# The attention context in 20 rows of a head instead of 32, its turned form in fewer PSUM banks, and the FFN weights turned inside the unit loop

### What is the reference?

```python
h = tok(x, W, b)                                  # [4, 3136, 192]
probs = softmax(q @ k.T / 4 + bias)               # per head
ctx = probs @ v                                   # per head, 16 columns
h = h + ctx                                       # heads side by side: 192
x0 = layernorm(h)
x1 = gelu((quant(x0) @ round(w1).T) * scales + b1)
out = h + (quant(x1) @ round(w2).T) * scales + b2
```

### What was edited?

A head's context has 20 rows in the scratch instead of 32, so a group has 80 instead of 128. The store becomes four DMAs, one for each head, which take 20 of its 32 partitions; the load of a unit stays one DMA. The transposes take 80 rows, and a unit's turned context takes two PSUM banks (two sub-tiles of 240 columns in each) instead of four. The weights' turned form gets banks of its own, and both the transposes of the weights and ScalarE's copies of them move from behind the loop to the place after unit 8. The loop over the units, which had a hardware loop for units 2 to 25, is written out for all 28.

```diff
+CW = 20
...
-            sp.sem_inc(ctx_out, 16)
+            sp.sem_inc(ctx_out, 16 * GROUP)
...
-                sp.dma_start(ctx_d[g, :, bass.ds(b * TOKENS + it * TILE, TILE)], ctx_sb[:]).then_inc(ctx_out, 16)
+                for h in range(GROUP):
+                    sp.dma_start(ctx_d[g, h * CW:(h + 1) * CW, bass.ds(b * TOKENS + it * TILE, TILE)],
+                                 ctx_sb[32 * h:32 * h + CW, :]).then_inc(ctx_out, 16)
...
-        cx = sb("cx", [128, 2, GROUPS, TILE], FP32)
+        cx = sb("cx", [GROUP * CW, 2, GROUPS, TILE], FP32)
...
-        def units(eng, first, body, second=lambda: None, third=lambda: None):
-
+        TURN_AT = 8
+
+        def units(eng, first, body, second=lambda: None, third=lambda: None, turning=lambda: None):
 
             first()
-            body(0, 0)
-            second()
-            body(1, 1)
-            third()
-            with eng.Fori(1, UNITS // 2 - 1) as t:
-                for p in (0, 1):
-                    body(2 * t + p, p)
-            body(UNITS - 2, 0)
-            body(UNITS - 1, 1)
+            for u in range(UNITS):
+                body(u, u % 2)
+                if u == 0:
+                    second()
+                if u == 1:
+                    third()
+                if u == TURN_AT:
+                    turning()
...
-            c_ps = part.enter_context(nc.psum_tensor("c_ps", [128, 2, SUBS, 512], FP32))
-            w1t_ps = c_ps[:, 0, 0:2, :].bitcast(BF16)
-            w2t_ps = c_ps[:, 0, 2:4, :].bitcast(BF16)
+            c_ps = part.enter_context(nc.psum_tensor("c_ps", [128, 2, SUBS // 2, 512], FP32))
+            w1t_ps = part.enter_context(nc.psum_tensor("w1t_ps", [128, 2, 1024], BF16))
+            w2t_ps = part.enter_context(nc.psum_tensor("w2t_ps", [128, 2, 1024], BF16))
...
-                            mm = nc.tensor.transpose(c_ps[0:SUB, p, s, g * 128:(g + 1) * 128], cx[:, p, g, s * SUB:(s + 1) * SUB], ident[:])
+                            at = (s % 2 * GROUPS + g) * GROUP * CW
+                            mm = nc.tensor.transpose(c_ps[0:SUB, p, s // 2, at:at + GROUP * CW], cx[:, p, g, s * SUB:(s + 1) * SUB],
+                                                     ident[0:GROUP * CW, 0:GROUP * CW])
                     mm.then_inc(S["c_ready"], 1)
...
-                units(pe, nothing, body)
-
-                pe.wait_ge(ident_cast, 1)
-                pe.wait_ge(link, 6)
-                pe.wait_ge(S["att_done"], UNITS)
+                def turning():
+                    pe.wait_ge(ident_cast, 1)
+                    pe.wait_ge(link, 6)
...
-                    c = c_ps[0:SUB, p, :, :].rearrange("q s (h w) -> q s h w", w=32)
+                    c = c_ps[0:SUB, p, :, 0:2 * HEADS * CW].rearrange("q a (h w) -> q a h w", w=CW)
...
-                units(act, first, body, second=rounded_weights)
+                def turning():
+                    act.wait_ge(w_turned, 1)
+                    nc.scalar.copy(w1t[:], w1t_ps[0:KC, :, 0:FFN]).then_inc(w_copied, 1)
+                    act.wait_ge(w_turned, 2)
+                    nc.scalar.copy(w2t[:].rearrange("p (a b) d -> p a (b d)", a=2), w2t_ps[:, :, 0:HALF * HIDDEN]).then_inc(w_copied, 1)
+
+                units(act, first, body, second=rounded_weights, turning=turning)
...
-    ctx_d = nc.dram_tensor("ctx_scratch", [GROUPS, 128, ALL], FP32).ap()
+    ctx_d = nc.dram_tensor("ctx_scratch", [GROUPS, GROUP * CW, ALL], FP32).ap()
```

More of the change, by code:

```diff
@@ L801, in _ @@
             groups(sp, lambda: shift_load(0, 0, 0), body)
-            sp.wait_ge(ctx_out, 16 * GROUPS * BATCH * TILES + 16)
+            sp.wait_ge(ctx_out, 16 * GROUP * (GROUPS * BATCH * TILES + 1))
         @block.tensor
@@ L912, in context @@
                 act.wait_ge(pv_done, n * STEPS + ((it + 1) * CHUNKS + PB))
-                act.wait_ge(ctx_out, n * (16 * TILES) + (it * 16 + 16))
+                act.wait_ge(ctx_out, n * (16 * GROUP * TILES) + (it + 1) * 16 * GROUP)
                 nc.scalar.copy(ctx_sb[:], o_ps[:, 0:TILE]).then_inc(o_copied, 1)
@@ L1134, in body @@
                         for g in range(GROUPS):
-                            mm = nc.tensor.transpose(c_ps[0:SUB, p, s, g * 128:(g + 1) * 128], cx[:, p, g, s * SUB:(s + 1) * SUB], ident[:])
+                            at = (s % 2 * GROUPS + g) * GROUP * CW
+                            mm = nc.tensor.transpose(c_ps[0:SUB, p, s // 2, at:at + GROUP * CW], cx[:, p, g, s * SUB:(s + 1) * SUB],
+                                                     ident[0:GROUP * CW, 0:GROUP * CW])
                     mm.then_inc(S["c_ready"], 1)
-                units(pe, nothing, body)
-                pe.wait_ge(ident_cast, 1)
-                pe.wait_ge(link, 6)
-                pe.wait_ge(S["att_done"], UNITS)
-                for c in range(2):
-                    for m in range(MT):
[L1145 to L1151, removed]
+                def turning():
+                    pe.wait_ge(ident_cast, 1)
+                    pe.wait_ge(link, 6)
+                    for c in range(2):
+                        for m in range(MT):
+                            mm = nc.tensor.transpose(w1t_ps[0:KC, c, m * 128:(m + 1) * 128], w1q[:, m, c * KC:(c + 1) * KC], ident_b[:])
+                    mm.then_inc(w_turned, 1)
+                    for m in range(MT):
+                        for c in range(2):
+                            at = (m % HALF) * HIDDEN + c * KC
+                            mm = nc.tensor.transpose(w2t_ps[:, m // HALF, at:at + KC], w2q[:, c, m * 128:(m + 1) * 128], ident_b[0:KC, 0:KC])
+                    mm.then_inc(w_turned, 1)
+                units(pe, nothing, body, turning=turning)
             @block.vector
@@ L1188, in context @@
                 def context(u, p):
-                    c = c_ps[0:SUB, p, :, :].rearrange("q s (h w) -> q s h w", w=32)
+                    c = c_ps[0:SUB, p, :, 0:2 * HEADS * CW].rearrange("q a (h w) -> q a h w", w=CW)
                     dve.wait_ge(S["c_ready"], u + 1)
-                    nc.vector.reciprocal(rec[:, p, :, :], c[:, :, 0:HEADS, HEAD_DIM]).then_inc(S["rec_done"], 1)
+                    nc.vector.reciprocal(rec[:, p, :, :].rearrange("q (a b) h -> q a (b h)", a=2), c[:, :, :, HEAD_DIM]).then_inc(S["rec_done"], 1)
                     dve.wait_ge(S["rec_done"], u + 1)
@@ L1195, in context @@
                         dve.wait_ge(S["h2_done"], u - 1)
-                    nc.vector.tensor_tensor(att[:, p, :, :].rearrange("q s (h w) -> q s h w", w=HEAD_DIM), c[:, :, 0:HEADS, 0:HEAD_DIM],
-                                            rec[:, p, :, :].unsqueeze(3).to_broadcast([SUB, SUBS, HEADS, HEAD_DIM]),
-                                            ALU.mult).then_inc(S["att_done"], 1)
+                    nc.vector.tensor_tensor(att[:, p, :, :].rearrange("q (a b) (h w) -> q a (b h) w", a=2, w=HEAD_DIM), c[:, :, :, 0:HEAD_DIM],
+                                            rec[:, p, :, :].rearrange("q (a b) h -> q a (b h)", a=2).unsqueeze(3)
+                                            .to_broadcast([SUB, 2, 2 * HEADS, HEAD_DIM]), ALU.mult).then_inc(S["att_done"], 1)
                 def statistics(u, p):
```

### Where does the old version spend its time?

One profiled execution on the slowest core, in us unless ns is written; L12 is line 12 of the kernel. 1 busy time (PEld: TensorE's weight loads), 2 busy tenths in 40 slices (PEclk: granted clock), 3 DMA queues, 4 the chain that ended last, 5 costly groups with the idle time before them and its releaser, 6 DMA issues. The chain is left out here.

```text
span 5465.4 us, 110097 instructions
## 1 busy us (share of the span) xinstructions
PE 5202.0 (95%) x44960; PEld 2137.4 (39%) x44960; DVE 5005.0 (92%) x9733; ACT 4033.4 (74%) x4877; POOL 202.1 (4%) x157
## 2 busy tenths in 40 slices
PE   8787999999999999999999999999999999999667
PEld 5453333333333333333333333333333333332345
DVE  4698999999999999999999999999999999992388
ACT  3233777777787777777777777877877777778469
POOL 2111000000000000000000000000000000000222
PEclk8998999999999999999999999999999999999778
DMA  5576003003003003011030030030030000000531
GB/s 153 166 188 129 15 7 46 7 5 48 5 6 47 6 5 48 5 25 28 7 46 6 5 48 5 6 46 7 5 48 5 7 5 6 5 7 5 152 101 49
DMA packets 196836, 206.25 MB, mean 38 GB/s; under 512 B 59375, under 2 KB 174706, under 8 KB 196270
## 3 DMA queue, kind: packets, MB, share of 16 engines
q1 hardware_dynamic: 192754, 189.67, 16.6%
q10 hardware_dynamic: 3584, 9.64, 0.6%
HBM read 119.39 MB, written 79.23 MB: 36 GB/s over the span
## 5 line engine op out<-in xcount | busy, mean ns | idle before, releaser
L941 DVE TENSOR_REDUCE tile_max<-s_ps 128x1 f32<-128x512 f32 (+1 forms) x8092 | 4344.3, 613 | 76.3 <-PE s_ps L818 69.6
L923 ACT ACTIVATE P<-st_ps 128x896 f32<-128x896 f32 x4200 | 3623.6, 914 | 948.7 <-PE st_ps L828 946.5
L828 PE MATMUL st_ps<-A,B 64*128 64x448 bf16 x16800 | 2114.3, 349 | 6.7 <-ACT P L923 0.2
L837 PE MATMUL o_ps<-P,V 128*17 128x448 f32 x16800 | 1986.9, 545 | 4.8 <-ACT P L923 4.8
L818 PE MATMUL s_ps<-B,A 63*128 63x512 bf16 (+1 forms) x8092 | 1727.0, 356 | 52.9 <-DVE tile_max L941 32.5
L818 PEld LDWEIGHTS s_ps<-B,A 63*128 63x128 bf16 x8092 | 573.2, 93 | 1751.3 <-DVE tile_max L941 1506.4
L828 PEld LDWEIGHTS st_ps<-A,B 64*128 64x128 bf16 x16800 | 1021.5, 94 | 470.4 <-ACT P L923 172.6
L837 PEld LDWEIGHTS o_ps<-P,V 128*17 128x17 f32 x16800 | 278.0, 95 | 665.7 <-issue 649.4
L1283 POOL TENSOR_TENSOR h<-h,att 112x768 f32 (+1 forms) x28 | 50.6, 1808 | 4699.1 <-DVE att L1196 4680.5
L513 DVE TENSOR_REDUCE tile_max<-s_ps 128x1 f32<-128x448 f32 x308 | 174.7, 616 | 43.4 <-PE s_ps L381 43.4
L1192 DVE RECIPROCAL rec<-c_ps 112x48 f32<-112x48 f32 x28 | 12.7, 454 | 195.9 <-PE c_ps L1135 193.0
(11 more groups left out here) (122 smaller groups left out, 1512.9 us busy)
## 6 DMA issues: line engine op xcount, KB each, us to landing
qk_scratch<-parts SPq DMA_DIRECT2D x84, 336.0 KB, 2.2
B<-qk_scratch SPq DMA_DIRECT2D x288, 98.0 KB, 8.7
A<-qk_scratch SPq DMA_DIRECT2D x288, 98.0 KB, 7.8
ctx_scratch<-ctx_sb SPq DMA_DIRECT2D x84, 224.0 KB, 1.9
cx<-ctx_scratch SPq DMA_DIRECT2D x28, 672.0 KB, 5.5
v_scratch<-v_sb SPq DMA_DIRECT2D x28, 357.0 KB, 3.6
V<-v_scratch SPq DMA_DIRECT2D x12, 816.0 KB, 14.2
pe_sb<-in_pe SPq DMA_DIRECT2D x28, 336.0 KB, 4.7
```

The costliest lines, as they stand in the source:

```text
L828: return nc.tensor.matmul(st_ps[:, r, e, 0:TILE], B[g][at, r, s, k * CHUNK:(k + 1) * CHUNK], A[g][at, r, s, it * TILE:(it + 1) * TILE], st ...
L837: mm = nc.tensor.matmul(o_ps[32 * h:32 * h + VW, 0:TILE], V[g][:, k, h, :], P[:, (g + step) % PB, h // 2, h % 2, :], start=(k == 0), stop= ...
L923: nc.scalar.activation(P[:, (g + step) % PB, r, :, :], st_ps[:, r, :, 0:TILE], ACT.Exp).then_inc(p_done, 1)
L941: nc.vector.reduce_max(tile_max[p][:, e, r, k - PORTIONS[p][0], m:m + 1], s_ps[:, bk, 0:width], axis=AX.X).then_inc(s_read, 1)
```

### What were the times without the change?

| what | us |
|---|---|
| time, median of 3 runs (5450.77 to 5468.8) | 5459.32 |
| time of the profiled execution | 5467.3 |
| its span | 5465.4 |
| last store of the context issued (one DMA, 0.33 to issue) | at 5108.28 |
| first of the FFN phase's DMA issues | at 5110.60 |
| first transpose of the context | at 5118.06 |
| weights' transposes, TensorE busy (0.84 and 0.98) | from 5234.89 |
| first FFN instruction on VectorE (L1356) | at 5243.09 |

### What did the forecast say?

The prediction took transfers to bound the FFN-head loop, with VectorE's 3.49 us round the next limit. Gains of 17 and 2 us less losses of 1 and 2 gave about 16 us: 5443 us, range 5431 to 5456.

### Did it help?

Change in run time: -0.19%.

The kernel took 5450.25 us in the median of 20 runs against 5460.15 us before: a ratio of 0.9981, with a 95% interval from 0.9974 to 0.9987, which is 9.9 us with a range of about 7 to 14. The profiled executions take part in this spread: the runs of the kernel after went from 5440 to 5457 us, those of before from 5442 to 5472, and the two profiles that stand beside each other here are a short one of after (span 5440.3) and a long one of before (5465.4). So the change is read from the stages, each with a second profile of the same kernel.

A forecast was written before the change was run, and what follows sets the result against it.

The forecast's parts named there:

- The loop at the head of the FFN phase is bound by its loads: 28-unit loop at the FFN phase's head: transfers bind it; about 0.6 us less for each unit, 17 us in all.
- three quarters of the bytes take three quarters of the time: FFN-head loop: a unit's loads fall from 1008 to 756 KB, taking 3.1 us at the same rate.
- VectorE's round of 3.49 us becomes the limit: FFN-head loop: with loads at 3.1 us a unit, VectorE's 3.49 us round with GpSimd's sum should set the pace.
- The context's landing falls from 5.5 to about 4.2 us: Context's two buffers: issue 0.4, landing about 4.2 and transposes 2.4 make 7.0 us for two units, 3.5 each.
- About 2 us are won at the first loads: Start of the FFN-head loop: about 2 us gained at the first loads, which land behind each other.
- The weights' transposes cost 1.8 us between two units: FFN-head loop: the moved weights' transposes now stand between two units, a loss of 1.8 us.
- The copies taken from behind the loop win nothing: Behind the loop: no gain, as ScalarE's copies ended at 5242.72 and VectorE's chain at 5242.76, so VectorE sets the end.
- The four stores cost 1 us ahead of the barrier: Before the barrier: the last store has three more issues of 0.33 us, a loss of 1 us.
- The rival: FFN-head loop: landings stay near 5.5 us, written-out code's fetch adds 0.7 us a unit; 5480 us; slower by over 0.3%: 0.08.

### Why was the prediction right in its direction and too large in its size?

The prediction was 5443 us with a range of 5431 to 5456, and the kernel took 5450.25: inside the range, in the forecast direction, with 9.9 us gained instead of some 16 to 17. The gain is 0.19%, so the favoured outcome, faster by over 0.3% (a chance of 0.50), did not come; a time within 0.3% had 0.42.

The main cause of the gain is the narrower context. With it alone, the hardware loop and the late turning of the weights kept, the kernel took 0.9982 of the time before, and the stage from the first transpose to the first FFN instruction on VectorE went from 125.0 and 123.8 us to 111.0. With the loop written out alone the kernel took 1.0001 of the time, and that stage 121.9 us. The whole change, at 0.9981, has 108.1 and 110.8 us. The narrower context brings both fewer bytes and shorter transposes. Fewer bytes reach the gain without the narrow transposes: with 128 rows kept, the loop written out and 280 of 448 columns loaded, the same 420 KB as after, the stage took 107.5 us. But there a unit's twelve transposes became shorter too (a mean of 1.89 us, at a granted clock of 0.84, against 2.3 with the loop written out alone, at 0.70), so what each brings stays open.

Point by point (a landing is the time from a load's issue to its arrival; a round is the time from one reciprocal on VectorE to the next, one unit):

- *The loop at the head of the FFN phase is bound by its loads, and a narrower load shortens a unit by about 0.6 us.* This held. Apart from the first four units, VectorE's round fell from 4.01 and 3.95 us to 3.36 and 3.46: 0.57 us on average.
- *At the same rate three quarters of the bytes take three quarters of the time, 3.1 us, so that VectorE's round of 3.49 us becomes the limit.* This step failed, in both halves, and the errors hid each other. The rate fell: the DMA engines were busy for 3.3 us of a unit before (a share of 0.83 times 4.01 or 3.95 us, for 1008 KB) and for 3.1 after (0.91 times 3.36 or 3.46 us, for 756 KB), 4 to 8% less time for 25% fewer bytes. The context took 2.16 us of them before and 1.67 after, 23% less for 37.5% fewer bytes, and the untouched hidden rows went from 1.15 to 1.36.

  And VectorE is not the limit. The round of 3.49 us ended with a wait of 0.37 us for the turned context; rounds without such a wait took 3.40 and 3.03 us in turn in the hardware loop, and 2.93 written out. The longer rounds are waits for loads, and after the change for both loads. The hidden rows have two buffers as the context has, and a load of 336 KB that lands in 4.7 us, GpSimd's sum of 1.8 and some 0.2 us between them make 6.7 us for two units, 3.35 each, against the 3.36 measured (in the second profile 4.9 us and 3.45, against 3.46). For the context a landing of 5.1 us, 1.85 for its twelve transposes and some 0.2 between them make some 7.1, 3.6 each, just above the round that was measured. In that stretch GpSimd waited 21 times for the hidden rows, and 7 times before; TensorE waited 21 times for the context, and 16 before. So the two round trips close together. No run changed the hidden rows' load alone, and which of the two sets the round is not shown. The sum for the hidden rows was there to be made before the change: their load landed in 5.0 us, which makes 3.5 us a unit, under the round of 4.01.
- *The context's landing falls from 5.5 to about 4.2 us, and with an issue of 0.4 and transposes of 2.4 its two buffers give 7.0 us for two units.* The sum came out by luck. The landing hardly moved: 5.5 and 4.9 us before, 5.1 and 5.2 after. What became shorter is the transposes: a unit's twelve took a mean of 2.3 and 2.5 us before and 1.85 after. And the issue stood in the sum twice, as a landing is counted from it. With only 64 of the 80 rows loaded, 20% fewer bytes of context, the landing was 4.9 us, and the round 3.30 us.

  Part of it is the shape of the load: the same 420 KB over 128 rows, which are then shorter, landed in 4.4 us, and a unit took 2.7 us of the DMA engines instead of 3.1. The Trainium skill, in "SBUF — State Buffer", section "Door 1: The DMA port swizzle (why `[64,N]` ≈ `[32,N]`)", has partitions 0 to 63 reach only 8 of the 16 ports by which a DMA writes, and by its table a further 16 partitions reach four more; by that rule an 80-row load fills its busiest ports as much as a 128-row load does. The runs agree in direction, and not in full: the same 420 KB took 1.67 us of the DMA engines over 80 rows and 1.49 over 128, but 128 rows of the full length took 2.16, and 64 rows of it, which by that rule fill the busiest ports as much, 1.36. Yet the better shape left the round at 3.28 us; GpSimd still waited for the hidden rows in 19 rounds, and TensorE for the context in 14.
- *About 2 us are won at the first loads.* Mis-sized: from VectorE's first round to its fifth 20.3 and 20.4 us became 19.1 and 19.6, 1 us. In these rounds VectorE also prepares the constants and rounds the weights.
- *The weights' transposes cost 1.8 us between two units.* Not settled. The round in which they fall took 5.21 and 5.43 us, 1.8 to 2 us above the mean, but in it both loads landed late (7.7 us for the context and 5.7 for the hidden rows; 7.3 and 6.7 in the second profile), and no run tells whether the transposes made them. The transposes themselves took 2.7 us of TensorE there, at the lower clock.
- *The copies taken from behind the loop win nothing, since VectorE's chain ends as late.* This held: 4.64 us from the last statistics to the first FFN instruction before, 4.63 after.
- *The four stores cost 1 us ahead of the barrier.* They cost about 0.5: from the last copy to the first transpose 10.4 and 10.7 us became 10.9 and 11.1.
- *The rival, landings that keep their length and a written-out loop that costs 0.7 us a unit,* was right in its first half, and wrong in the second: with the loop written out alone the kernel took 1.0001 of the time.

That the DMA engines have little left to give for loads of this shape is shown by the third buffer: with three for both loads, the landings rose from 5.1 and 4.7 us to 8.0 and 7.6, the DMA engines were busy for all of the stretch, and the round fell only to 3.23 us. In the unit loop the limits lie close together: a deeper queue meets busy DMA engines, and freer DMA engines (a share of 0.83 with the same bytes over 128 rows) meet two-buffer round trips.

One gap stays open. The stages of the profiles add up to 14.9 - 0.5 = 14.4 us of gain, just past the end of the interval of 9.9 us (7 to 14). The token phase alone moved by up to 9.8 us between profiles with no change to it, and two profiles a side do not resolve the remaining 4.5 us.

### What carries over to other kernels?

When a loop has two streams of loads, work out the round trip of each by itself (landing plus the work that frees the buffer, over the number of buffers): shrinking one stream should gain only down to the other's round. A landing is no constant in that sum; here a third buffer took it from 5.1 us to 8.0. Do not scale a load's time by its bytes when its shape changes; here 25% fewer bytes of a unit, with the rows cut from 128 to 80, bought 4 to 8% of the DMA engines' time. Before a round is called an engine's own, look for a wait inside it: the 3.49 us held one of 0.37. And read a stage from two executions before two spans are subtracted: 25 us between two profiles were 10 us of change.

### What did the hardware show that was not expected?

The transposes became narrower, and their clock fell. In the stretch of the loop from the fifth round the granted clock was 0.69 and 0.61 of full speed before, and 0.50, the lower of the two levels (1.2 and 2.4 GHz), all through the stretch after, although TensorE was busy for a like share of it (52.9 of 92.1 us, then 43.3 of 77.2). With the same bytes over 128 rows it was 0.84, at 42.6 us busy of 75.4. The weight load of one transpose had a median of 213 ns before (217 in the second profile), 217 after with 80 rows, and 134 in the kernel with the same bytes over 128 rows, whose line comes first:

```profile
L1134 PEld LDWEIGHTS c_ps<-ident_f,cx x336: 130/134/218, 5113.5 to 5210.5; 128*112 128x112 f32 x168
```

```profile
L1140 PEld LDWEIGHTS c_ps<-ident_f,cx x336: 167/217/218, 5110.3 to 5208.0; 80*112 80x112 f32 x168
```

So a narrower transpose took less time in its matmul (a median of 341 ns instead of 421) and not in its weight load, and a unit's twelve transposes take 1.85 us. What the lower clock costs the round is not shown: TensorE waits for loads in nearly every unit, but a buffer of the context comes free only when its transposes are done, so their length is part of that round trip.
